# Two-head attention with centred queries and keys: the start of the kernel rearranged

**Trace summary.** How to read it: one execution, slowest core, us unless ns; L and a number is a source line. 1 busy time by engine, 2 the same in 40 slices (tenths; PEclk the granted TensorE clock), 3 DMA queues, 4 the chain that set the end, 5 groups by cost and what they waited for, 6 DMA issues and landing times.

```text
span 449.6 us, 13505 instructions; the slowest of 8 cores (447.1 to 449.6 us)
## 1 busy us (share of the span) xinstructions
PE 421.1 (94%) x4800; PEld 358.5 (80%) x4800; DVE 364.3 (81%) x827; ACT 296.4 (66%) x1249; POOL 300.5 (67%) x574
## 2 busy tenths in 40 slices
PE   2488999999999999999999999999999999999974
PEld 2486788888888888888888888888888888777764
DVE  2788888988889888888888888888888888766652
ACT  2211777767776777677767776777667766777772
POOL 2722777777777777767776777677777777566641
PEclk9889999999999999999999999999999999999998
DMA  7242656656675666656665576566666644455642
GB/s 154 70 122 65 157 119 165 177 168 155 170 178 164 164 157 176 173 138 173 183 170 160 144 182 181 132 172 179 180 158 154 172 131 122 123 152 139 169 137 101
DMA packets 107139, 68.41 MB, mean 152 GB/s; under 512 B 73920, under 2 KB 90688, under 8 KB 107072
## 3 DMA queue, kind: packets, MB, share of 16 engines
q1 hardware_dynamic: 107072, 67.54, 57.3%
HBM read 17.17 MB, written 16.78 MB: 76 GB/s over the span
## 4 chain that ended last, share of the span: by engine, by line
PE 85%; DVE 7%; POOL 3%; ACT 3%; DMA 2%; issue 1%; SPq 0%; DVEq 0%
PE o_bank L491 15%; PE s_banks L466 13%; PE t_bank L478 12%; PE vru_banks L452 11%; PE qk_bank L441 7%; PE vru_banks L453 6%; PE qk_bank L442 6%; PE qk_bank L443 6%; PE vru_banks L454 6%; POOL attn L240 2%; ACT attn L267 2%; DMA x_in<-x 2%; DVE qk L321 1%; DVE vr L337 1%; DVE xsum L329 1%
## 5 line engine op out<-in xcount | busy, mean ns | idle before, releaser
L240 POOL TENSOR_SCALAR attn<-attn,row_inv,unary 128x128 f32<-128x128 f32 x504 | 219.9, 451 | 115.7 <-DVE row_inv L356 115.4
L267 ACT ACTIVATE attn<-s_banks,neg_max 128x128 f32<-128x128 f32 x472 | 169.4, 385 | 55.4 <-DVE neg_max L350 55.4
L261 ACT COPY attn_t<-t_bank 128x512 f32<-128x512 f32 x128 | 75.8, 592 | 58.6 <-PE t_bank L478 57.4
L267 ACT ACTIVATION_READ_ACCUMULATOR attn<-s_banks,neg_max 128x1 f32 x472 | 105.4, 223 | 0.0
L229 POOL TENSOR_TENSOR x_lo<-x_in,x_hi 128x512 fp32r<-128x512 f32 x64 | 81.7, 1280 | 23.2 <-ACT x_hi L257 23.2
L452 PE MATMUL vru_banks<-wvru_hi,x_lo 128*128 128x258 f32 x240 | 81.1, 338 | 16.0 <-POOL x_lo L229 8.9
L337 DVE TENSOR_TENSOR vr<-vru_banks,bvru 128x512 f32<-128x512 f32 x120 | 82.2, 685 | 15.4 <-PE vru_banks L454 15.4
L321 DVE TENSOR_TENSOR qk<-qk_bank,offset 128x512 f32<-128x512 f32 x128 | 87.6, 685 | 2.6 <-PE qk_bank L443 2.5
L350 DVE TENSOR_REDUCE neg_max<-s_banks 128x4 f32<-128x512 f32 x118 | 75.9, 684 | 13.2 <-PE s_banks L466 13.2
L478 PE MATMUL t_bank<-ident,attn 128*128 128x128 f32 x512 | 77.8, 274 | 6.9 <-DVE attn L362 3.1
L478 PEld LDWEIGHTS t_bank<-ident,attn 128*128 128x128 f32 x512 | 62.7, 141 | 25.5 <-POOL attn L240 6.4
(11 more groups left out here) (53 smaller groups left out, 423.8 us busy)
## 6 DMA issues: line engine op xcount, KB each, us to landing
x_in<-x SPq DMA_DIRECT2D x64, 256.0 KB, 3.1
qk<-qk SPq DMA_DIRECT2D x128, 128.0 KB, 3.1
v<-vr SPq DMA_DIRECT2D x256, 64.0 KB, 2.4
out<-o_sb SPq DMA_DIRECT2D x64, 256.0 KB, 3.1
wvru<-w_vru SPq DMA_DIRECT2D x1, 129.0 KB, 2.5
bvru<-b_vru SPq DMA_DIRECT2D x1, 129.0 KB, 7.5
wqk<-w_qk SPq DMA_DIRECT2D x1, 128.0 KB, 7.5
bqk<-b_qk SPq DMA_DIRECT2D x1, 2.0 KB, 6.6
```

The lines of the kernel that those rows point to most:

```text
L240: last = nc.gpsimd.tensor_scalar(attn[:, c % ATTN_RING, g, b, :], attn[:, c % ATTN_RING, g, b, :], row_inv[:, c % 2, g, b:b + 1], unary[:, ...
L267: last = nc.scalar.activation(attn[:, c % ATTN_RING, g, b, :], score_banks(c)[:, g * BANK + b * N:g * BANK + (b + 1) * N], ACT.Exp, bias=n ...
```

**Timings so far.**

| what | before |
|---|---|
| median of 3 runs (lowest to highest) | 453.01 us (452.8 to 453.63) |
| profiled execution, its own time | 451.45 us |
| span of its slowest core (all cores) | 449.6 us (447.1 to 449.6) |
| TensorE matmul busy | 421.1 us, 94% |
| TensorE weight load busy | 358.5 us, 80% |
| VectorE busy | 364.3 us, 81% |
| ScalarE busy | 296.4 us, 66% |
| GpSimd busy | 300.5 us, 67% |
| share of TensorE in the chain that ended last | 85% |
| share of VectorE in it | 7% |
| mean granted clock of TensorE, slowest core | 0.989 |

**Reference program.**

```python
unary  = softmax(x @ unary_w.T + unary_b, axis=1)              # over the 128 tokens
query  = (x @ wq_w.T + wq_b).reshape(bs * 2, 128, 64)
key    = (x @ wk_w.T + wk_b).reshape(bs * 2, 128, 64)
value  = (x @ wv_w.T + wv_b).reshape(bs * 2, 128, 64)
mu_q, mu_k = query - mean(query, axis=1), key - mean(key, axis=1)
pair   = softmax(einsum('bnd,bmd->bnm', mu_q, mu_k) / sqrt(64), axis=2)
output = ((unary + pair) @ value).reshape(bs, 128, 128) + x @ res_w.T + res_b
```

**Change tried.** The bias row is loaded once (a row of 258 values) and spread over the partitions by a product with a row of ones on TensorE and a copy on VectorE, where before one DMA wrote it to all 128 partitions. The inputs of groups 1 and 2 are loaded ahead of the query and key weights, and that of group 3 behind them. The constants of the query and key weights are made by ScalarE (scaling and high part) and GpSimd (the rest) in the third and fourth step, and not by VectorE; the scaling of `w_mean` by 1/128 goes into the operation that makes `offset`. TensorE does 22 products of the identity with itself ahead of its first work. In every second step of a span of eight, TensorE's transposes of the unary softmax and VectorE's copy of them move behind that step's projection of the keys and its copies. The diff, cut:

```diff
         b_centred = sb("b_centred", [A, 2])
+        ones = sb("ones", [1, F])
+        b_row = sb("b_row", [1, VRU])
         bvru = sb("bvru", [F, VRU])
...
         DMA = 16
-        CONSTANTS = 4
+        CONSTANTS = 5
+        WARM = 22
         SHARED = 2
...
             sp.dma_start(wvru[:, :], w_vru).then_inc(wvru_loaded, DMA)
-            load(0)
-            sp.dma_start(bvru[:, :], b_vru.partition_broadcast(F)).then_inc(bvru_loaded, DMA)
-            for t in range(1, 4):
+            sp.dma_start(b_row[:, :], b_vru.unsqueeze(0)).then_inc(b_row_loaded, DMA)
+            for t in range(0, 3):
                 load(t)
-            sp.dma_start(wqk[:, :, :], w_qk).then_inc(qk_weights_loaded, DMA)
-            sp.dma_start(bqk[:, :, :], b_qk).then_inc(qk_weights_loaded, DMA)
+            sp.dma_start(wqk[:, :, :], w_qk).then_inc(wqk_loaded, DMA)
+            load(3)
+            sp.dma_start(bqk[:, :, :], b_qk).then_inc(bqk_loaded, DMA)
             for t in range(4, X_RING):
...
         def _(pool):
+            nc.gpsimd.memset(ones[:, :], 1.0).then_inc(ones_ready, 1)
             nc.gpsimd.memset(ident[:, :], 0.0).then_inc(ident_zeroed, 1)
...
+            def constants():
+
+                pool.wait_ge(wqk_hi_ready, 1)
+                for r in range(NH):
+                    nc.gpsimd.tensor_tensor(w_mean[:, :, r, :], wqk[:, :, 0:DPH], wqk[:, :, DPH:A], ALU.add).then_inc(constants_ready, 1)
+                nc.gpsimd.tensor_tensor(wqk_lo[:, :, :], wqk[:, :, :], wqk_hi[:, :, :].bitcast(F32), ALU.subtract).then_inc(constants_ready, 1)
+                pool.wait_ge(bqk_loaded, DMA)
+                nc.gpsimd.tensor_tensor(b_centred[:, :], bqk[:, 0, :], bqk[:, 1, :], ALU.subtract).then_inc(constant_step, 1)
+                pool.wait_ge(constant_step, 1)
+                nc.gpsimd.tensor_scalar(b_centred[:, QUERY:KEY], b_centred[:, QUERY:KEY], INV_SQRT / NH, None,
+                                        ALU.mult).then_inc(constants_ready, 1)
+                nc.gpsimd.tensor_scalar(b_centred[:, KEY:], b_centred[:, KEY:], 1.0 / NH, None, ALU.mult).then_inc(constants_ready, 1)
+
             for s in range(FIRST, LAST):
                     low_part(s + SPAN + 1)
+                if s == FIRST + 3:
+                    constants()
                 if exists(s - 2):
...
                     high_part(a)
+                if s == FIRST + 2:
+                    act.wait_ge(wqk_loaded, DMA)
+                    nc.scalar.mul(wqk[:, QUERY, :], wqk[:, QUERY, :], INV_SQRT).then_inc(wq_scaled, 1)
+                    act.wait_ge(wq_scaled, 1)
+                    nc.scalar.copy(wqk_hi[:, :, :], wqk[:, :, :]).then_inc(wqk_hi_ready, 1)
                 if exists(c):
...
             nc.vector.tensor_tensor(wvru_lo[:, :], wvru[:, :], wvru_hi[:, :].bitcast(F32), ALU.subtract).then_inc(wvru_lo_ready, 1)
-            dve.wait_ge(bvru_loaded, DMA)
-
-            def constants():
-
-                dve.wait_ge(qk_weights_loaded, 2 * DMA)
-                nc.vector.tensor_scalar(wqk[:, QUERY, :], wqk[:, QUERY, :], INV_SQRT, None, ALU.mult).then_inc(constant_step, 1)
-                nc.vector.tensor_tensor(b_centred[:, :], bqk[:, 0, :], bqk[:, 1, :], ALU.subtract).then_inc(constant_step, 1)
-                dve.wait_ge(constant_step, 2)
-                nc.vector.tensor_copy(wqk_hi[:, :, :], wqk[:, :, :]).then_inc(constant_step, 1)
-
-                for r in range(NH):
-                    nc.vector.tensor_tensor(w_mean[:, :, r, :], wqk[:, :, 0:DPH], wqk[:, :, DPH:A], ALU.add).then_inc(constant_step, 1)
-
-                nc.vector.tensor_scalar(b_centred[:, QUERY:KEY], b_centred[:, QUERY:KEY], INV_SQRT / NH, None,
-                                        ALU.mult).then_inc(constants_ready, 1)
-                nc.vector.tensor_scalar(b_centred[:, KEY:], b_centred[:, KEY:], 1.0 / NH, None, ALU.mult).then_inc(constants_ready, 1)
-                dve.wait_ge(constant_step, 2 + 1 + NH)
-                nc.vector.tensor_tensor(wqk_lo[:, :, :], wqk[:, :, :], wqk_hi[:, :, :].bitcast(F32), ALU.subtract).then_inc(constants_ready, 1)
-                nc.vector.tensor_scalar(w_mean[:, :, :, :], w_mean[:, :, :, :], 1.0 / N, None, ALU.mult).then_inc(constants_ready, 1)
-                dve.wait_ge(constants_ready, CONSTANTS)
+            dve.wait_ge(b_spread, 1)
+            nc.vector.tensor_copy(bvru[:, :], qk_bank[:, 0:VRU]).then_inc(bvru_ready, 1)
+            dve.wait_ge(bvru_ready, 1)
...
                         AX.X, ALU.max, negate=True).then_inc(u_max_ready, 1)
-                if j == 1 and exists(s - 1):
-                    dve.wait_ge(unary_turned, span(s))
-                    nc.vector.tensor_copy(unary[:, s // SPAN % 2, :, :],
-                                          span_bank[:, 0:NH * SPAN_BS].rearrange("p (g b) -> p g b", g=NH)
-                                          ).then_inc(unary_copied, 1)
                 if exists(s):
...
                         weights(c, 1)
-                if s == FIRST + 2:
-                    constants()
+                if j == 1 and exists(s - 1):
+                    dve.wait_ge(unary_turned, span(s))
+                    nc.vector.tensor_copy(unary[:, s // SPAN % 2, :, :],
+                                          span_bank[:, 0:NH * SPAN_BS].rearrange("p (g b) -> p g b", g=NH)
+                                          ).then_inc(unary_copied, 1)
                 if j == SPAN - 1 and exists(s + 1):
                     wait(dve, qk_copied, 2 * s + 2)
-                    nc.vector.tensor_tensor(
+                    nc.vector.scalar_tensor_tensor(
                         offset[:, :, :, :].rearrange("p w g b -> p w (g b)"),
+                        span_bank[:, 0:2 * NH * SPAN_BS].rearrange("p (w n) -> p w n", w=2),
+                        -1.0 / N,
                         b_centred[:, :].unsqueeze(2).broadcast_to([A, 2, NH * SPAN_BS]),
-                        span_bank[:, 0:2 * NH * SPAN_BS].rearrange("p (w n) -> p w n", w=2),
-                        ALU.subtract).then_inc(offset_ready, 1)
+                        ALU.mult, ALU.add).then_inc(offset_ready, 1)
         def _(pe):
+            pe.wait_ge(ident_ready, 1)
+            for _ in range(WARM):
+                nc.tensor.matmul(t_bank[:, 0:N], ident[:, :], ident[:, :], start=True, stop=True)
+            pe.wait_ge(ones_ready, 1)
+            pe.wait_ge(b_row_loaded, DMA)
+            nc.tensor.matmul(qk_bank[:, 0:VRU], ones[:, :], b_row[:, :], start=True, stop=True).then_inc(b_spread, 1)
             pe.wait_ge(wvru_lo_ready, 1)
                 wait(pe, qk_copied, 2 * s + which)
+                if s == 0 and which == QUERY:
+                    pe.wait_ge(bvru_ready, 1)
                 hi, lo = (part[:, s % SPLIT_RING, :, :].rearrange("p b f -> p (b f)") for part in (x_hi, x_lo))
...
                     last.then_inc(u_turned, 1)
-                if j == 1 and exists(s - 1):
-
-                    pe.wait_ge(u_soft_ready, span(s))
-                    for g in range(NH):
-                        last = nc.tensor.transpose(span_bank[:, g * SPAN_BS:(g + 1) * SPAN_BS],
-                                                   u_soft[:, g, :, :].rearrange("p h f -> p (h f)"),
-                                                   ident[0:SPAN_BS, 0:SPAN_BS])
-                    last.then_inc(unary_turned, 1)
                 if exists(s):
...
                     project(s, KEY)
+                if j == 1 and exists(s - 1):
+
+                    pe.wait_ge(u_soft_ready, span(s))
+                    for g in range(NH):
+                        last = nc.tensor.transpose(span_bank[:, g * SPAN_BS:(g + 1) * SPAN_BS],
+                                                   u_soft[:, g, :, :].rearrange("p h f -> p (h f)"),
+                                                   ident[0:SPAN_BS, 0:SPAN_BS])
+                    last.then_inc(unary_turned, 1)
                 if s == -1:
-                    pe.wait_ge(ident_ready, 1)
                     pe.wait_ge(constants_ready, CONSTANTS)
```

More of the change, by code:

```diff
@@ L116, in attention_kernel @@
         out_stored = [sem(f"out_stored{r}") for r in range(OUT_RING)]
-        wvru_loaded, bvru_loaded, qk_weights_loaded = sem("wvru_loaded"), sem("bvru_loaded"), sem("qk_weights_loaded")
+        wvru_loaded, b_row_loaded = sem("wvru_loaded"), sem("b_row_loaded")
+        wqk_loaded, bqk_loaded = sem("wqk_loaded"), sem("bqk_loaded")
+        ones_ready, b_spread, bvru_ready = sem("ones_ready"), sem("b_spread"), sem("bvru_ready")
+        wq_scaled, wqk_hi_ready = sem("wq_scaled"), sem("wqk_hi_ready")
         ident_zeroed, ident_ready = sem("ident_zeroed"), sem("ident_ready")
```

**Estimate beforehand.** VectorE's row was taken to bound the fill, with TensorE full from about 45 us. Fill 7.1 us and softmax 1 us gave 8 us off 453.0, less 0.5 us for late inputs: 445.5 us, range 443.3 to 449.5.

**After the run.** Faster: a run takes 1.7% less time than it did.

| what | before | after |
|---|---|---|
| median of 4 runs (lowest to highest) | 452.9 us (452.58 to 453.63) | 445.08 us (445.03 to 446.27) |
| ratio after to before, 95% interval | | 0.9829 (0.9814 to 0.9843) |
| profiled execution, its own time | 451.45 us | 446.27 us |
| spans of the cores in it | 447.1 to 449.6 us | 440.3 to 444.5 us |
| TensorE matmul busy | 421.1 us | 426.8 us |

The kernel is 1.7% faster, 7.8 us by the medians. The profiled execution of after was the longest of its four; in the other three the slowest core took 443.2 or 443.3 us. So the two profiles lie 5.2 us apart and not 7.8 (451.45 and 446.27 us). In some executions a whole die runs at a lower clock from start to end; they are left out of all medians and ratios, which matters for one row of the experiments, where one of eight executions took 489.9 us and the median with it would be 450.8 us.

The account below looks back on a forecast made before the run.

Parts of the forecast that it names:

- The fill, and VectorE in it, sets what can be gained: Start of the kernel: VectorE sets the fill up to 33.31 us; TensorE, busy from about 45 us, can only begin earlier.
- the constants of the query weights taken off VectorE: In the fill: making these constants costs VectorE's row 4.85 us, from 15.47 to 20.32 us.
- The sum: Fill ends at 26.2 us instead of 33.3, 7.1 us; with the softmax's 1 us, 8 us off 453.0, less 0.5 us.
- half of a ninth: End of the fill: 1.3 us of VectorE work for half of the ninth group, after eight groups at 1.92 us.
- VectorE starts near 9.5 us, behind the 22 products: Start of the fill: identity products take about 7 us from 1.6 us on; VectorE starts after them and the spreading product.
- VectorE then runs through at 1.92 us a group: In the fill: inputs no longer wait behind the bias, so VectorE does eight groups at 1.92 us each.
- The 0.5 us kept back for late inputs: In the fill: 0.5 us taken off the 8 us gain for inputs that land late.
- The strongest way to slower, a low clock in the fill: Low clock makes twelve products take 2.57 us a group; no fill gain, 0.2 us wait per span, 454.6 us; slower 0.03.
- The softmax's wait, 1 us: Second step of the first span: TensorE no longer waits for the unary softmax, estimated 1 us; later spans hide most.

**Why the prediction was right.**

The prediction was 445.5 us (443.3 to 449.5), faster with a chance of 0.93. Measured: 445.08 us against 452.9 us.

**The fill, and VectorE in it, sets what can be gained: right.** The prediction said that TensorE is full from 45 us on and that only the start can move. On the slowest cores of the two profiles the end of the fill moved from 32.3 to 25.4 us, 6.9 us; the 354 us behind it are 0.6 us longer and the end of the program 1.2 us, so these two executions differ by 5.1 us on the core and 5.2 us in their own times. The 7.8 us of the medians hold 2.6 us more, and no trace shows where they are, since the profiled execution of before was shorter than the others (451.45 us against a median of 452.9).

**The main cause: the constants of the query weights taken off VectorE.** With them put back there alone, the kernel took 450.45 us, 5.4 of the 7.8 us gone (5.1 by the ratios to the kernel before). Taken off VectorE alone in the kernel before, they brought 3.6 us (4.5 by the ratio), so how much is theirs depends on what else is in the kernel. The prediction gave them 4.85 us, the time that they occupied VectorE, and left out what comes behind them: while VectorE made them TensorE stood still, its clock fell (0.53 of full speed from 20 to 25 us), and on the slowest core a group behind them took VectorE 3.20 us instead of 1.93. With 18 products of the identity on TensorE during the constants the clock stayed at 1.00 and 1.1 to 1.3 us came back. The kernel before had the same slow group. Its timeline, and its row of busy time:

```profile
21.83 0.55 PE L452 MATMUL vru_banks<-wvru_hi,x_lo 128*128 128x258 f32 x1 [5.24 <-DVE u_logit L343]
...
22.26 0.68 DVE L329 TENSOR_REDUCE xsum<-x_in 128x8 f32<-128x512 f32 x1
...
25.46 0.68 DVE L329 TENSOR_REDUCE xsum<-x_in 128x8 f32<-128x512 f32 x1
```

```profile
20.00:25.00 5.00, 3.17 (x15) 3.21 (x16) 3.88 (x11) 0.62 (x1) 0.49 (x1) 0.50 0.37 102
```

**The sum: right, in part by luck.** The prediction took it between the two ends of VectorE's row, so the missing price did not hurt it: the old end at 33.3 us had the slow group in it. It put the new end at 26.2 us, and 26.4 us was measured on the slowest core of after. But it got there by a start at 9.5 us, eight groups, and 1.3 us for half of a ninth. The measured row has a start at 10.84 us on that core and eight groups, no half: VectorE hands over when the eighth is done, and the old end at 33.3 us is that of the eighth group too. The start was 1.3 us too early, the half group 1.3 us too much, and the two cancel. On the core with the earliest start, 9.54 us, the end is at 25.14 us.

**VectorE starts near 9.5 us, behind the 22 products: right on the two best cores.** The products took 6.77 us on one core and 8.07 us on the slowest (7 estimated), as its pace doubled at different times although all began at 1.65 us: near 5 us on the first, near 8 us on the slowest. The Trainium skill, "TensorE: Matmul & The Clock Gate", Part 1, says that the point of the rise depends on where the first matmul falls in a window that runs on by itself. The traces agree that it differs between the cores of one run, but by more than the 0.5 us to either side that the page gives: the products alone end 1.3 us apart. The chain of the fastest core:

```profile
1.65 6.77 PE t_bank L446 x44
8.42 0.64 PE qk_bank L449 x2
9.06 0.02 issue
9.08 0.44 DVE bvru L326
9.52 0.02 issue
9.54 0.69 DVE xsum L339
```

**VectorE then runs through at 1.92 us a group: right,** 1.93 us, no wait, on every core. The 0.5 us kept back for late inputs was not needed: with the inputs behind a one-row bias they come in time. With the bias spread by DMA and the old order, some cores were starved again and the fill ended at up to 26.8 us.

**The strongest way to slower, a low clock in the fill: it did not come,** the granted clock was 1.00 from 20 to 30 us. Nor are the 22 products what prevents it: without them the kernel took 445.5 us. Once VectorE no longer makes it pause, TensorE's own value products raise the clock: in that run VectorE's second group took 2.58 us, with a product of TensorE every 0.21 us, and every later one 1.93, with one every 0.12 us.

**The softmax's wait, 1 us: the right mechanism, the term mis-sized.** In the first span the step with the wait took 5.64 us before and 5.18 us after, 0.46 us. But with the old order put back into the new kernel it took 448.1 us, 3 us more: the wait of 1.57 us brought the clock down on six of eight cores (0.80 to 0.86 of full speed on the slowest). The slowest core of before had the wait without the fall, so its rows could not show this price; one other core of that profile had the fall, and took 6.52 us for the step with the wait. How much of the 7.8 us is due to this move is therefore between 0.5 and 3 us, depending on what is compared. That the executions of before that were not profiled had this fall on their slowest core, and are longer for it, is possible and not shown; in the executions of before beside the other runs the slowest core's mean granted clock was 0.980 to 0.988, in the profiled one 0.989.

**What was given back.** The end of the program varies with the clock: the rest behind the last `w_mean` product took 62.6 us on one core and 64.9 us on another of the same run. From 435 to 440 us the granted clock was 0.50 on the slow one, as its row of busy time shows, and 1.00 on the fast one:

```profile
435.00:440.00 5.00, 4.73 (x54) 3.98 (x56) 0.86 (x2) 1.17 (x2) 0.00 (x0) 0.50 0.03 11
```

```profile
435.00:440.00 5.00, 1.75 (x38) 1.41 (x36) 1.38 (x2) 0.58 (x1) 0.00 (x0) 1.00 0.27 107
```

In the kernel before, all cores took 63.6 to 63.9 us there. As the slowest core counts, about 1 us of the gain is lost to this in the profiled run. Why the clock falls there on some cores and not on others was not tried.

**What to carry to other kernels.**

Work that stalls TensorE's feeder costs twice: its own time, and the pace of TensorE after the pause, here 3.85 us and 1.6 us. So take the granted clock of the stretch behind a pause into the price, and move one-time work to engines that idle in the fill. Predict a fill from its two ends, the start and the number of groups times the pace of the engine that sets it, with the groups counted between the same two marks in the old profile; the single parts of such a change overlap and don't sum.

**What the runs showed of the hardware.**

Some operations of VectorE cost several times as much beside GpSimd. Scaling the query weights (128x128) took 1.33 us in the kernel before while GpSimd made a low part, and 0.22 us with GpSimd idle in the kernel after with the constants put back on VectorE; the difference of `wqk_lo`, the other way round, took 0.41 us with GpSimd idle and 1.47 us beside it. Not all are hit: VectorE's sums of `x` and its additions on values in PSUM took 0.68 us beside GpSimd's low parts and without them. The rows of the tile `wqk` on VectorE, the kernel before and then that one:

```profile
L303 DVE TENSOR_SCALAR wqk<-wqk x1: 1334/1334/1334, 15.4 to 15.4; 128x128 f32<-128x128 f32 x1
...
L315 DVE TENSOR_TENSOR wqk_lo<-wqk,wqk_hi x1: 412/412/412, 19.7 to 19.7; 128x256 fp32r<-128x256 f32 x1
```

```profile
L313 DVE TENSOR_SCALAR wqk<-wqk x1: 218/218/218, 14.7 to 14.7; 128x128 f32<-128x128 f32 x1
...
L325 DVE TENSOR_TENSOR wqk_lo<-wqk,wqk_hi x1: 1472/1472/1472, 16.8 to 16.8; 128x256 fp32r<-128x256 f32 x1
```

The Trainium skill, "GPSIMD Engine Reference", section 1, says that GpSimd's interfaces to SBUF are shared with VectorE, and that VectorE's instructions in a two-port mode or with two SBUF inputs contend for them. The rows of `wqk_lo`, which has two inputs in SBUF, agree; in which mode the scaling ran, no row shows. In the kernel after GpSimd made the constants from 11.74 to 14.03 us, and VectorE's row shows no wait for it.

A pause of TensorE of 1.6 us was enough, on six of eight cores of one run and on one of eight of another, for the clock to be lower behind it. One of 4.2 us was followed by products every 0.21 us instead of 0.12 on the slowest core, and by a lower clock on all eight.
